# A query product moved by two steps, and the order of the last subtractions, in a two-layer graph attention kernel

**Profiler page.** How to read it: one execution, slowest core, us unless ns; L and a number is a source line. 1 busy time by engine, 2 the same in 40 slices (tenths; PEclk the granted TensorE clock), 3 DMA queues, 4 the chain that set the end, 5 groups by cost and what they waited for, 6 DMA issues and landing times.

```text
span 2219.8 us, 37282 instructions
## 1 busy us (share of the span) xinstructions
PE 2124.6 (96%) x14616; PEld 1969.2 (89%) x14616; DVE 1897.4 (85%) x2371; ACT 1010.7 (46%) x1413; POOL 642.6 (29%) x525
## 2 busy tenths in 40 slices
PE   7888968999999999999999999999999999999996
PEld 6888967888999999999999999999999999999986
DVE  7999976999978887898789878888888878887887
ACT  4676763334443444344444444344434443444334
POOL 0333336767421242114211422143213321331000
PEclk9999989999999999999999999999999999999998
DMA  3434317554422332233322323233323322332221
GB/s 115 163 116 142 118 55 244 196 170 152 147 90 97 105 124 94 92 103 120 99 93 97 124 98 98 96 122 102 100 96 111 108 93 98 114 106 91 86 67 39
DMA packets 90365, 248.51 MB, mean 112 GB/s; under 512 B 10208, under 2 KB 34400, under 8 KB 88032
## 3 DMA queue, kind: packets, MB, share of 16 engines
q1 hardware_dynamic: 67456, 176.45, 24.0%
q0 software_dynamic: 20288, 68.17, 9.4%
q10 hardware_dynamic: 2464, 1.71, 0.2%
HBM read 208.54 MB, written 37.75 MB: 111 GB/s over the span
## 4 chain that ended last, share of the span: by engine, by line
PE 75%; DVE 5%; issue 2%; ACT 1%; POOL 0%; DVEq 0%; ACTq 0%
PE l_acc L969 10%; PE l_acc L971 10%; PE l_acc L970 10%; PE l_score L909 10%; PE l_score L908 10%; PE l_score L907 10%; PE l_extra L907 5%; PE l_extra L909 5%; PE l_extra L908 5%; DVE l_pt_lo L1081 1%; DVE l_ring L1173 1%; PE l_extra L920 1%; PE l_extra L924 1%; DVE xt L1150 0%; DVE l_run L1163 0%
## 5 line engine op out<-in xcount | busy, mean ns | idle before, releaser
L969 PE MATMUL l_acc<-l_vp_hi,l_pt_hi 128*128 128x258 f32 x2048 | 585.6, 286 | 13.8 <-DVE x L1199 9.9
L853 POOL TENSOR_TENSOR l_w_lo<-w_raw,l_w_hi 128x512 fp32r<-128x512 f32 x182 | 300.0, 1648 | 1023.5 <-ACT l_w_hi L997 1022.1
L971 PE MATMUL l_acc<-l_vp_hi,l_pt_lo 128*128 128x258 f32 x2048 | 578.2, 282 | 0.0
L970 PE MATMUL l_acc<-l_vp_lo,l_pt_hi 128*128 128x256 f32 x2048 | 575.7, 281 | 0.0
L1017 ACT ACTIVATE l_ring<-l_ring 128x1024 f32<-128x1024 f32 x164 | 174.0, 1061 | 530.9 <-DVE l_ring L1173 530.9
L907 PE MATMUL l_score<-l_qt_hi,l_kt_hi 128*128 128x512 f32 x1024 | 404.5, 395 | 4.7 <-DVE l_ring L1150 2.6
L909 PE MATMUL l_score<-l_qt_hi,l_kt_lo 128*128 128x512 f32 x1024 | 403.8, 394 | 0.0
L969 PEld LDWEIGHTS l_acc<-l_vp_hi,l_pt_hi 128*128 128x128 f32 x2048 | 387.6, 189 | 18.0 <-issue 10.9
L908 PE MATMUL l_score<-l_qt_lo,l_kt_hi 128*128 128x512 f32 x1024 | 403.6, 394 | 0.0
L970 PEld LDWEIGHTS l_acc<-l_vp_lo,l_pt_hi 128*128 128x128 f32 x2048 | 389.6, 190 | 1.9
L971 PEld LDWEIGHTS l_acc<-l_vp_hi,l_pt_lo 128*128 128x128 f32 x2048 | 387.9, 189 | 0.0
(11 more groups left out here) (183 smaller groups left out, 4197.8 us busy)
## 6 DMA issues: line engine op xcount, KB each, us to landing
l_bias_t<-bias_scratch SPq DMA_DIRECT2D x224, 512.0 KB, 3.3
l_adj_n<-in_adj_dram SPq DMA_DIRECT2D x8, 2048.0 KB, 8.0
at_scratch<-l_raw SPq DMA_DIRECT2D x64, 256.0 KB, 2.1
l_bias_t<-at_scratch SPq DMA_DIRECT2D x32, 512.0 KB, 3.8
bias_scratch<-l_bias_t POOLq DMA_DIRECT2D x32, 512.0 KB, 3.6
w_raw<-in_L_gnn_Wv_dram POOLq DMA_DIRECT2D x64, 256.0 KB, 3.3
w_raw<-in_L_gnn_Wq_dram POOLq DMA_DIRECT2D x62, 256.0 KB, 3.3
w_raw<-in_L_gnn_Wk_dram POOLq DMA_DIRECT2D x56, 256.0 KB, 3.3
```

Source lines behind the costliest of these rows:

```text
L853: nc.gpsimd.tensor_tensor(lo, w_raw_tile(w), hi.bitcast(f32), ALU.subtract).then_inc(w_lo_pool, 1)
L969: nc.tensor.matmul(acc[:, t, 0:VW], pt_hi[p % 2][:, rc, rows], v_hi, start=first, stop=False)
L970: nc.tensor.matmul(acc[:, t, 0:D], pt_hi[p % 2][:, rc, rows], v_lo, start=False, stop=False)
L971: last = nc.tensor.matmul(acc[:, t, 0:VW], pt_lo[p % 2][:, rc, rows], v_hi, start=False, stop=end)
```

**Old kernel.**

| | before |
|---|---|
| median of 3 runs | 2222.83 us (2221.62 to 2225.57) |
| profiled execution, its own time | 2221.62 us |
| span of the profiled execution | 2219.8 us |
| TensorE matmuls busy | 2124.6 us, 96% |
| VectorE busy | 1897.4 us, 85% |
| ScalarE busy | 1010.7 us, 46% |
| GpSimd busy | 642.6 us, 29% |
| mean granted TensorE clock | 0.988 |

**Reference program.**

```python
def _L1_gnn_ref(x, spatial_encoding, edge_encoding, Wq, Wk, Wv, Wout):   # both encodings are adj
    n, d = x.shape                                    # 2048, 256
    h = Wq.shape[1] // d                              # 8
    q = (x @ Wq).reshape(h, n, d)
    k = (x @ Wk).reshape(h, n, d)
    v = (x @ Wv).reshape(h, n, d)
    a = jnp.einsum('hnd,hmd->hnm', q, k) * d ** (-0.5)
    a = a + spatial_encoding + edge_encoding
    mask = spatial_encoding == 0.0
    a = jnp.where(mask, -1000000.0, a)
    a = jax.nn.softmax(a, axis=-1)
    a = jnp.where(mask, 0.0, a)
    out = jnp.einsum('hnm,hmd->hnd', a, v)
    out = out.transpose(1, 0, 2).reshape(n, h * d)
    return out @ Wout
x = _layernorm(x + _L1_gnn_ref(...))
```

**Modification.** The first half of a head's last query block is projected at step 21 of the head, where it was at step 19. On VectorE the extras of the drain (the last unit's maximum and shift) come behind attention_lo of their step, as in all other steps, where they stood ahead of it; the first subtraction of the last unit moves behind its shift, and a wait ahead of the last shift copy goes.

```diff
-    Q_AT = {2: ((1, 0), (1, 1)), 13: ((2, 0),), 14: ((2, 1),), 19: ((3, 0),), 22: ((3, 1),), 28: ((4, 0),), 29: ((4, 1),)}
+    Q_AT = {2: ((1, 0), (1, 1)), 13: ((2, 0),), 14: ((2, 1),), 21: ((3, 0),), 22: ((3, 1),), 28: ((4, 0),), 29: ((4, 1),)}
...
                 elif kind == "shift":
-                    if a == UNITS - 1:
-                        dve.wait_ge(shifted, a * C)
                     nc.vector.tensor_copy(shift[:], extra[n % 2][:]).then_inc(x_free, 1)
...
                 if 0 <= step - BEHIND < PAIRS - TAIL:
                     subtract_max(step - BEHIND)
-                if step >= PAIRS:
-                    for item in extras(step):
-                        extra_lo(item)
-                if PAIRS - TAIL <= step - BEHIND + 1 < PAIRS:
+                elif PAIRS - TAIL <= step - BEHIND + 1 < PAIRS:
                     subtract_max(step - BEHIND + 1)
...
-                for item in extras(step) if step < PAIRS else ():
+                for item in extras(step):
                     extra_lo(item)
+                if step - BEHIND + 1 == PAIRS - TAIL:
+                    subtract_max(PAIRS - TAIL)
```

**Outcome.** Change in run time: +0.63%.

| | before | after |
|---|---|---|
| median | 2222.22 us (2220.65 to 2225.57, 4 runs) | 2237.06 us (2236.39 to 2239.91, 4 runs) |
| profiled execution, its own time | 2221.62 us | 2236.93 us |
| span | 2219.8 us | 2235.1 us |
| TensorE busy | 2124.6 us | 2126.6 us |
| ratio of the runs | | 1.0063, 95% interval 1.0051 to 1.0075 |

The kernel is 0.63% slower. TensorE has the same 14616 matmuls and is busy for 2 us more; the other 13 us of the longer span are idle time. The lines of the file move by two behind the removed wait: the update that was L1199 is L1197, the subtraction that was L1173 is L1171.

What follows compares the result with a forecast made beforehand. TensorE was taken to bound the second layer, busy for all 600 us from 1000 to 1600 us. Sum: 2222.8 + 10.2 (step 19 gaps) + 3.2 (drain) = 2236.2 us; predicted 2236 us, range 2229 to 2242.

Steps and rivals of the forecast that it cites:

- A saturated TensorE gains nothing from a move: Second layer, 1000 to 1600 us: TensorE busy all 600 us, so moved work gains nothing but can open a lost gap.
- The gap at step 19: Step 19 of every head: without its product TensorE idles behind VectorE's output as at step 27 of the last head, 1.28 us.
- The first term: Step 19 of all eight heads: eight gaps of 1.28 us on TensorE, 10.2 us in the sum.
- The drain: VectorE's order in the drain: maximum, shift copy and subtraction no longer hidden under ScalarE's work, 3.2 us in the sum.
- the gap that ends with the second-last output: TensorE's 3.66 us gap in the drain before the accumulation of pair 248, to grow by about 3.2 us.
- The removed wait: Semaphore wait ahead of the drain's last shift copy: its removal costs nothing visible.
- The strongest way to the other side: Step 19 gaps do not open, accumulations behind the gap hold the drain: 2222 us; within 0.2% had chance 0.06.
- the one place without cover: Step 27 of the last head: only output step without another TensorE product; TensorE idle 1.28 us behind the update.

**Why the prediction was right.**

The change made the kernel 0.63% slower, 2237.1 us against 2222.2; forecast were 2236 us. The main cause is a gap of 1.3 us on TensorE in each of the eight heads, where the moved query product had covered VectorE's taking of an output. With that move alone the kernel took 2232.0 us, 9.6 us more than the 2222.5 of 27 runs of the kernel before. The rest is the new order of VectorE's work in the drain, about 3.4 us in the traces. One step of the forecast was wrong, on how the drain's delay would show on TensorE, and one statement did not hold for the first head; both are told below.

**A saturated TensorE gains nothing from a move.** The prediction said so from a stretch of 600 us without idle time. It held: busy time grew by 2 us, and the other 13 us of the longer span were idle time.

**The gap at step 19.** The prediction took its size from the one output step that had no product beside it, step 27 of the last head, with 1.28 us. After the change TensorE waited 1.29 us at step 19 of the last head, 7.7 us in all in the six heads between the first and the last, where it had not waited, and 22.7 us in all for outputs where it was 9.9 (these also hold the drain's longer wait). In a step without a product TensorE has 5.8 us of work between the start of one accumulation and the start of the next, while VectorE has 6.7 us from the end of one step's scores to the end of the output, and it starts 0.2 us later. The product of about 1.4 us makes up the difference. It must be in that step, but need not be this one: with the two products of the block at steps 18 and 19 the time was 2221.5 us, the same as before.

That TensorE could not go on with the next scores during the wait follows from the program, and twice: they stand behind the accumulation, and they need the one scores buffer, to which VectorE adds the bias only behind the output (at 2101.01 us, where the output ended at 2101.09 and the accumulation began at 2101.24). The Trainium skill, "PSUM — Partial Sum Buffer", section "Engine vs sequencer instructions", says that matmuls start and complete in program order. By that rule a late accumulation holds every matmul behind it; the trace agrees, as no score matmul runs in any of the 1.3 us gaps, though it shows no case in which the next scores were ready during one.

**That VectorE's order made the gap.** The prediction had the accumulation wait for VectorE's output; that the output is late because a subtraction of 1.1 us stands ahead of it was not in it. A run showed that: with the product still at step 21, but the output taken ahead of the subtraction, the gaps were 0.15 us and the kernel took 2222.4 us.

**The first term was a little large.** Forecast were eight times 1.28, 10.2 us, and the move alone cost 9.6 us (7 to 14 by the interval). The waits of the trace agree with the forecast: 7.7 us in six heads, 1.3 more than before in the first and 1.3 in the last.

**The drain.** The prediction had the maximum, and then the shift copy and a subtraction, leave the time in which VectorE waited for ScalarE, which made 1.1 and 2 us; it entered 3.2 in its sum. In the trace the way from the last fold to the output grew by 3.4 us: 1.0 by the maximum, 1.9 by copy and subtraction, and 0.5 at the next low part, which the prediction left out, mostly a wait of 0.42 us for ScalarE, which got its pair later. With the drain's order alone the median rose by 2.2 us (0.9 to 5.3). Over the whole drain, two traces of each order, paired by the clock of the accumulation right behind the second-last output, differ by 3.4 us both times (49.1 against 45.65 us at 0.50, 47.9 against 44.5 at about 0.75), so the traces size it better than the measured times do.

The prediction let the gap that ends with the second-last output grow by the whole 3.2 us. That step was wrong: the gap grew by 2.4 us only, from 3.66 to 6.05. The waits ahead of it did not take up the rest: 2.30 us for the column maximum came, while the waits of 0.98 and 2.10 us for low parts shrank to none and 0.35 us, 0.4 less together. TensorE was busy for 1.4 us longer instead, with its clock at 0.67 in the mean of the 5.1 us behind the wait of 2.30 us; 2.4 less 0.4 and 1.4 more make the 3.4. The delay on VectorE was near the forecast all the same, as VectorE took that output right behind its own subtraction, without a wait for TensorE.

**The removed wait** was called free, and the trace before agrees. The shift copy started 1.31 us after the subtraction that it waited for (2172.26 to 2173.57); without the wait VectorE starts its next operation 1.13 us after such a subtraction (2097.89 to 2099.02). The 0.2 us are not lost, since VectorE then stood for 0.15 us for ScalarE at the next low part anyway. No run takes out this wait alone.

**The strongest way to the other side** had been that the gaps do not open as VectorE is ahead of its position in the last head. It was not: the gap came in every head, and the drain's delay did not hide behind its accumulations either. The prediction also named step 27 of the last head as the one place without cover. The first head had waits of 2.18 and 2.79 us at steps 19 and 27 although each has a product there; its wait at step 19 became 3.61 us, 1.4 more, so the size per head held there as well. That the first head would add the same was not argued.

**What to carry to other kernels.**

When one engine is full and has nothing else that is ready, ask of each piece of work what it covers besides what it computes: in a step where another engine has a longer list, a piece of work can be the cover for it, and moving it elsewhere opens a gap. Find such a step's price in a place of the trace that already lacks the cover. The cheaper mend may be the other engine's order: work that someone waits for goes first, as with the output ahead of the subtraction, and work that nobody waits for goes into the time in which that engine would wait anyway.

**What the runs showed of the hardware.**

TensorE's clock fell in the drain at points that differ from run to run. Windows of the profile, in the columns of the earlier trace rows; the clock is the third number from the end. First the accumulation of pair 248 of the kernel before, then the one of pair 247 with the query product moved alone:

```profile
2183.70:2189.30 5.60, 5.57 (x26) 5.60 (x27) 2.80 (x4) 0.00 (x0) 0.00 (x0) 0.50 0.00 0
```

```profile
2188.00:2191.00 3.00, 2.69 (x12) 2.69 (x13) 3.00 (x5) 2.17 (x3) 0.00 (x0) 0.53 0.01 3
```

At 0.50 the 24 matmuls of an accumulation took 5.3 us from the first start to the next start behind them (2183.73 to 2189.02), against 2.8 at 1.00 (2094.15 to 2096.99 after the change). 0.50 is the lower level, 1.2 GHz. Before it TensorE had stood for 3.66 us. In the second case it fell one accumulation earlier, behind a gap of 2.1 us. The Trainium skill, "TensorE: Matmul & The Clock Gate", section "What's actually happening", has the clock at 1.2 or 2.4 GHz by how busy TensorE has been. The trace agrees: it shows 0.50 behind the drain's gaps and 1.00 in the 1540 us without long gaps, and gaps of 1.3 us did not bring it down there.

It also moves in the first head. After the change there is this stretch, at whose start the wait of 3.61 us at step 19 ends. The kernel with the move alone has 0.91 there and a wait of 3.63 us, and the kernel before has 1.00 there and a wait of 2.18 us:

```profile
470.00:490.00 20.00, 18.23 (x107) 17.16 (x108) 16.19 (x19) 7.00 (x8) 10.39 (x7) 0.83 0.40 126
```

Such places make spans of single executions differ by 2 to 3 us. From the first fold to the last the kernel after took 1784.3 us, and the one with the move alone 1781.6 us, though the two have the same code there. So a term of 2 or 3 us must be read from the chain of waits, or from many runs.
